# A state-space layer with a quantized gate: the stages before the recurrence become one block by chunks of 512 tokens, and u times step size moves into the recurrence

### Which function is being tuned?

```python
xn = layernorm(x)
u, gate = split(xn @ W_in.T)                      # 2048 + 2048 columns
u = silu(causal_conv4(u))                         # along the tokens
ts, B, C = split(u @ W_x.T, (64, 16, 16))         # each rms-normed
dt = softplus(ts @ W_dt.T + b_dt)                 # the step size
state = state * exp(dt * A) + (dt * u) * B        # scan over the tokens, 2048 x 16 states
y = ((state * C).sum(-1) + u * D) * silu(gate)
s = y @ W_out.T
h = silu(qlinear(xn, gate_q, A, B)) * qlinear(xn, up_q, A, B)
out = x + s * silu(qlinear(h, down_q, A, B))
```

### What does the change do?

Norm, projection, small stage and step sizes become one block that goes chunk by chunk: 64 units (chunk, tile), in order. In chunk 0 each tile of W_in is split into its fp16 parts (high on ScalarE, low now on GpSimd) and stored; in chunks 1 to 3 the parts are loaded again for each unit. The last three columns of a unit are kept for the convolution of the next chunk (halo). While a chunk is projected, the norm of the next chunk and the rms norms, step sizes and stores of the last one run between the units; the step sizes of the last chunk come behind the last unit. exp of the negative absolute value is made from 2 min(x, 0) - x instead of Abs. u times step size is made in this block for chunk 0 alone (16 tiles); for chunks 1 to 3 the recurrence loads u itself, and GpSimd multiplies it by the step size in slots 8 to 11 of the step before, 48 multiplications of 128x512 in all. The rest of the recurrence is unchanged. The diff, cut to its core:

```diff
+            xt = sb(st, "xt", [P, TPC, H])
+            xn = sb(st, "xn", [P, 2, H])
+            wraw = sb(st, "wraw", [P, 2, HK * P])
+            ww = sb(st, "ww", [P, 3, 2, HK * P], F16)
...
+            def dt_slot(w):
+                return 4 + w * 11 // 16
+            def dt_of(q):
+                return [w for w in range(DT) if dt_slot(w) == q]
+            def dt_ready(u):
+                return [(c, g) for c in range(C - 1) for g in range(G) if (c + 1) * DT + dt_slot(J * g + J - 1) == u]
...
+            LOW_AT = {60: 0, 61: 1, 62: 2}
+            LAST = DT * C
...
+                    def load_raw(w):
+                        least(sp, f_lo, w - 1)
+                        sp.dma_start(wraw[:, w % 2, :], win[w]).then_inc(f_w[w % 2], 16)
+                    def store_w(w):
+                        sp.wait_ge(f_lo, LEAD + w + 1)
+                        sp.dma_start(w_s[w], ww[:, w % 3, :, :]).then_inc(f_ws[w % 3], 16)
+                    def reload_w(u):
+                        sp.wait_ge(f_mm, LEAD + u - 2)
+                        sp.dma_start(ww[:, u % 3, :, :], w_s[u % DT]).then_inc(f_ww[u % 3], 16)
+                    def store_u(u):
+                        c, w = divmod(u, DT)
+                        sp.wait_ge(f_u, LEAD + u + 1)
+                        sp.dma_start(u_s[w // J, c, :, w % J, :], ub[:, u % 4, :]).then_inc(f_us[u % 4], 16)
+                    def store_dt(c, g):
+                        b = (c * G + g) % 2
+                        sp.wait_ge(f_dt, LEAD + c * G + g + 1)
+                        sp.dma_start(dt_s[g, c], mx[:, b, :, :]).then_inc(f_ds[b], 16)
+                    def store_bt(c):
+                        sp.wait_ge(f_ts, LEAD + c + 1)
+                        sp.dma_start(bt_s[:, c * T:(c + 1) * T], tsb[R:R + N, c % 2, :]).then_inc(f_bt, 16)
...
+                    def load_du(g):
+                        if g == 0:
+                            sp.wait_ge(f_xn, LEAD + TT)
+                            for b in range(2):
+                                sp.wait_ge(f_ds[b], LEAD + 16 * G // 2)
+                            for b in range(4):
+                                sp.wait_ge(f_us[b], LEAD + 16 * DT // 4)
+                        else:
+                            sp.wait_ge(f_ru, LEAD + 48 * g)
+                        sp.dma_start(reload[0], dt_s[g, 0]).then_inc(f_ru, 16)
+                        sp.dma_start(reload[1], u_s[g, 0]).then_inc(f_ru, 16)
+                    def store_du(g):
+                        sp.wait_ge(f_du, LEAD + g + 1)
+                        sp.dma_start(du_s[g], reload[1]).then_inc(f_ru, 16)
...
+                    for u in range(LAST + 2):
+                        c, q = place(u)
+                        if u + 2 < DT:
+                            store_w(u + 2)
+                            if u + 4 < DT:
+                                load_raw(u + 4)
+                        elif u + 2 < LAST:
+                            if u + 2 == DT:
+                                for b in range(3):
+                                    sp.wait_ge(f_ws[b], LEAD + 16 * fresh(DT - 1 - (DT - 1 - b) % 3))
+                            reload_w(u + 2)
+                        if u >= 2:
+                            store_u(u - 2)
+                        if u == 0:
+                            load_x(1)
+                        if q == 15 and 1 <= c + 1 < C - 1:
+                            load_x(c + 2)
...
+                        if c >= 1 and q == 5:
+                            store_bt(c - 1)
+                        for dc, g in dt_ready(u - 3):
+                            store_dt(dc, g)
+                        if c == C - 1 and q < 12:
+                            if q % 3 == 0:
+                                load_du(q // 3)
+                            if q % 3 == 2:
+                                store_du(q // 3)
...
+                    def weight_high(w):
+                        act.wait_ge(f_w[w % 2], LEAD + 16 * (w // 2 + 1))
+                        act.activation(wraw[:, w % 2, :], wraw[:, w % 2, :], ACT.Copy, scale=WS).then_inc(f_sc, 1)
+                        if w >= 3:
+                            act.wait_ge(f_mm, LEAD + w - 2)
+                            act.wait_ge(f_ws[w % 3], LEAD + 16 * fresh(w - 3))
+                        act.wait_ge(f_sc, LEAD + w + 1)
+                        act.activation(ww[:, w % 3, 0, :], wraw[:, w % 2, :], ACT.Copy).then_inc(f_hi, 1)
...
+                    def evict(u):
+                        act.wait_ge(f_mm, LEAD + u + 1)
+                        if u >= 4:
+                            act.wait_ge(f_cv, LEAD + 4 * (u - 3))
+                            act.wait_ge(f_hs, LEAD + min(u - 3, LAST - DT))
+                        act.activation(xp[:, u % 4, K - 1:K - 1 + T], main[u % 2][:, :], ACT.Copy, scale=1.0 / WS
+                                       ).then_inc(f_ev, 1)
+                    def tanh(u):
+                        act.wait_ge(f_cv, LEAD + 4 * (u + 1))
+                        least(act, f_u, u - 1)
+                        act.activation(eb[:, u % 2, :], xc[:, u % 2, :], ACT.Tanh).then_inc(f_e, 1)
...
+                    def relu(c, w):
+                        k = c * G + w // J
+                        act.wait_ge(f_pre, LEAD + c * DT + w + 1)
+                        if k == 0:
+                            act.wait_ge(f_bl, LEAD + 3)
+                        if k >= 2:
+                            act.wait_ge(f_ds[k % 2], LEAD + 16 * (k // 2))
+                        act.activation(mx[:, k % 2, w % J, :], misc[((DT + 1) * c + 1 + w) % 3][:, :], ACT.Relu,
+                                       bias=bd[:, w:w + 1]).then_inc(f_mx, 1)
+                    def exp(c, w):
+                        k = c * G + w // J
+                        act.wait_ge(f_nab, LEAD + c * DT + w + 1)
+                        act.activation(ab[:, k % 2, w % J, :], ab[:, k % 2, w % J, :], ACT.Exp, bias=bd[:, w:w + 1]
+                                       ).then_inc(f_ex, 1)
+                    def log(c, g):
+                        k = c * G + g
+                        act.wait_ge(f_ex, LEAD + 4 * k + 4)
+                        act.activation(ab[:, k % 2, :, :], ab[:, k % 2, :, :], ACT.Ln, bias=1.0).then_inc(f_ln, 1)
...
+                    def conv(u):
+                        c, w = divmod(u, DT)
+                        v.wait_ge(f_ev, LEAD + u + 1)
+                        least(v, f_hl, u - DT + 1)
+                        b = u % 2
+                        v.tensor_scalar(xc[:, b, :], xp[:, u % 4, 0:T], cw[:, w, 0:1], cb[:, w:w + 1],
+                                        ALU.mult, ALU.add).then_inc(f_cv, 1)
+                        for j in range(1, K):
+                            v.wait_ge(f_cv, LEAD + u * 4 + j)
+                            v.scalar_tensor_tensor(xc[:, b, :], xp[:, u % 4, j:j + T], cw[:, w, j:j + 1],
+                                                   xc[:, b, :], ALU.mult, ALU.add).then_inc(f_cv, 1)
+                    def silu(u):
+                        v.wait_ge(f_e, LEAD + u + 1)
+                        if u >= 4:
+                            v.wait_ge(f_us[u % 4], LEAD + 16 * (u // 4))
+                            v.wait_ge(f_wx, LEAD + u - 3)
+                        v.scalar_tensor_tensor(ub[:, u % 4, :], eb[:, u % 2, :], 1.0, xc[:, u % 2, :],
+                                               ALU.add, ALU.mult).then_inc(f_u, 1)
...
+                    def negative(c, w):
+                        k = c * G + w // J
+                        pre = misc[((DT + 1) * c + 1 + w) % 3]
+                        if c == C - 1:
+                            v.wait_ge(f_pre, LEAD + c * DT + w + 1)
+                            v.wait_ge(f_ds[k % 2], LEAD + 16 * (k // 2))
+                            v.tensor_scalar(mx[:, k % 2, w % J, :], pre[:, :], bd[:, w:w + 1], 0.0, ALU.add, ALU.max
+                                            ).then_inc(f_z, 1)
+                            v.wait_ge(f_z, LEAD + 4 + w + 1)
+                        else:
+                            v.wait_ge(f_mx, LEAD + c * DT + w + 1)
+                        if k == 0:
+                            v.wait_ge(f_bs, LEAD + 32)
+                        least(v, f_dt, k - 1)
+                        v.scalar_tensor_tensor(ab[:, k % 2, w % J, :], mx[:, k % 2, w % J, :], -2.0, pre[:, :],
+                                               ALU.mult, ALU.add).then_inc(f_nab, 1)
...
+                    def weight_low(w):
+                        pool.wait_ge(f_hi, LEAD + w + 1)
+                        pool.tensor_tensor(ww[:, w % 3, 1, :], wraw[:, w % 2, :], ww[:, w % 3, 0, :], ALU.subtract
+                                           ).then_inc(f_lo, 1)
+                    def dt_sum(c, g):
+                        k = c * G + g
+                        pool.wait_ge(f_ln, LEAD + k + 1)
+                        pool.tensor_tensor(mx[:, k % 2, :, :], mx[:, k % 2, :, :], ab[:, k % 2, :, :], ALU.add
```

(246 more changed lines are left out.)

556 lines of the change are left out of this document (210 added, 346 removed).

### Where does the old version spend its time?

The page is one execution under the profiler, slowest core; times in us unless marked ns, Lnnn a source line. Parts: engine busy times, 40 slices in busy tenths (PEclk is TensorE's granted clock), DMA queues, the critical chain, the costliest instruction groups (busy, mean ns, idle before and its releaser), DMA issues.

```text
span 3032.1 us, 42354 instructions
## 1 busy us (share of the span) xinstructions
PE 2781.1 (92%) x15432; PEld 1605.1 (53%) x15432; DVE 2322.8 (77%) x2464; ACT 1540.3 (51%) x2512; POOL 1894.3 (62%) x822
## 2 busy tenths in 40 slices
PE   3999996763799999999999999998999999899999
PEld 3455554321455555555555555555666666556644
DVE  6344554233799999988888888889899999999910
ACT  2222112465566666677777776765455455555400
POOL 0000000244788998888888887888677788899811
PEclk7999997655899999999999999998999999999999
DMA  3121113377545655444454544465445545766541
GB/s 114 58 71 62 62 62 91 128 270 275 182 155 176 192 156 168 148 134 154 128 154 126 159 133 146 132 204 159 130 127 146 145 136 143 240 181 182 152 122 63
DMA packets 349448, 436.95 MB, mean 144 GB/s; under 512 B 169312, under 2 KB 178912, under 8 KB 348416
## 3 DMA queue, kind: packets, MB, share of 16 engines
q1 hardware_dynamic: 349264, 434.54, 47.4%
HBM read 296.37 MB, written 138.10 MB: 143 GB/s over the span
## 4 chain that ended last, share of the span: by engine, by line
PE 44%; DVE 18%; issue 6%; DMA 4%; POOL 1%; ACT 1%; SPq 1%; DVEq 0%; POOLq 0%; ACTq 0%
DVE inj L1165 10%; PE turned L1353 9%; PE bank L1395 9%; PE bank L1397 9%; PE bank L1423 8%; DVE ysum L1183 6%; PE bank L1471 6%; PE back L1437 2%; DMA gs_s<-work 1%; PE bank L1406 1%; DVE work L1219 1%; DMA h_s<-work 1%; DMA work<-in_wout 1%; POOL inj L1301 1%; PE bank L1376 1%
## 5 line engine op out<-in xcount | busy, mean ns | idle before, releaser
L1301 POOL TENSOR_TENSOR inj<-dub,bb 128x2048 f32<-128x2048 f32 x256 | 1161.2, 4536 | 312.2 <-PE turned L1353 294.6
L1165 DVE TENSOR_TENSOR_SCAN inj<-decay,carry,inj 128x512 f32<-128x512 f32 x1024 | 1284.0, 1270 | 28.5 <-POOL inj L1301 17.3
L1018 ACT ACTIVATE decay<-dtb,aneg 128x512 f32<-128x512 f32 x1024 | 704.8, 688 | 716.1 <-DVE inj L1165 710.6
L1353 PE MATMUL turned<-ident,inj 128*128 128x128 f32 x4096 | 627.2, 276 | 35.9 <-DVE inj L1165 24.4
L1353 PEld LDWEIGHTS turned<-ident,inj 128*128 128x128 f32 x4096 | 503.6, 142 | 249.6 <-DVE inj L1165 77.3
L1183 DVE SCALAR_TENSOR_TENSOR ysum<-turned,cT,ysum 128x512 f32<-128x512 f32 x721 | 528.1, 733 | 116.5 <-PE turned L1353 115.3
L1395 PE MATMUL bank<-xx,work 128*128 128x512 f16 x1408 | 534.4, 380 | 0.6 <-ACT work L1031 0.6
L1397 PE MATMUL bank<-xx,work 128*128 128x512 f16 x1408 | 534.4, 380 | 0.0
L569 POOL TENSOR_TENSOR du<-mx,du 128x2048 f32<-128x2048 f32 x16 | 86.2, 5406 | 664.5 <-DVE mx L560 664.5
L1376 PE MATMUL bank<-xx,work 128*128 128x512 f16 x1536 | 375.4, 381 | 43.4 <-POOL work L1281 43.4
L1310 POOL TENSOR_TENSOR ysum<-ysum,work 128x512 f32<-128x512 f32 x239 | 305.8, 1280 | 10.5 <-ACT work L1056 10.5
(11 more groups left out here) (135 smaller groups left out, 2947.2 us busy)
## 6 DMA issues: line engine op xcount, KB each, us to landing
bb<-bt_s SPq DMA_DIRECT2D x128, 512.0 KB, 5.7
work<-in_gu_q SPq DMA_DIRECT2D x88, 256.0 KB, 3.0
h_s<-work SPq DMA_DIRECT2D x88, 256.0 KB, 3.5
u_s<-ub SPq DMA_DIRECT2D x16, 1024.0 KB, 5.0
du<-u_s SPq DMA_DIRECT2D x16, 1024.0 KB, 6.3
dt_s<-mx SPq DMA_DIRECT2D x16, 1024.0 KB, 5.6
du_s<-du SPq DMA_DIRECT2D x16, 1024.0 KB, 4.7
dtb<-dt_s SPq DMA_DIRECT2D x32, 512.0 KB, 8.8
```

Of the source, the lines that this page charges most:

```text
L1018: act.activation(decay[j % 2][:, :], dtb[:, step % 2, j, :], ACT.Exp, scale=aneg[:, step % G * J + j, n:n + 1]).then_inc(s_dec, 1)
L1165: v.tensor_tensor_scan(inj[:, s % RING, j, :], decay[j % 2][:, :], inj[:, s % RING, j, :], carry[:, step % G * J + j, n:n + 1], ALU.mult, ...
L1301: pool.tensor_tensor(inj[:, e % RING, :, :], dub[:, step % 2, :, :], bb[:, e % 8:e % 8 + 1, :].broadcast_to([P, J, T]), ALU.mult).then_inc ...
L1353: mm = pe.transpose(turned[t % 2][:, j * P:(j + 1) * P], inj[:, s % RING, j, t * P:(t + 1) * P], ident[:, :])
```

### What were the times without the change?

| | before |
|---|---|
| median of 3 runs | 3034.5 us (3032.97 to 3039.14) |
| profiled execution, own time | 3033.94 us |
| span in the profile | 3032.1 us |
| mean granted TensorE clock | 0.944 |
| busy: PE, DVE, ACT, POOL | 2781.1, 2322.8, 1540.3, 1894.3 us |

### Did it help?

Faster: a run takes 5.3% less time than it did.

The changed kernel takes 2877.03 us (median of 4 runs) against 3035.07 us before; the ratio is 0.9474, 95% interval 0.9461 to 0.9487: 158 us, or 5.3%, faster. One of the four runs took 2921.65 us at a granted clock of 0.937, against 0.981 to 0.984 in the other three (2872.27 to 2881.23 us), and the ratio leaves this slow run out. The profiled execution took 2872.82 us, its span is 2871.0 us.

A forecast was written before the change was run, and what follows sets the result against it. The prediction took TensorE to bound the fused block: 42 + 463 + 55 = 560 us instead of about 760, so 200 us less, with 12 us charged to the recurrence. It forecast 2847 us, range 2810 to 2900.

The forecast's parts named there:

- The main cause: Ahead of the recurrence: serial stages move between TensorE's projection units, so it can start at 560 us instead of about 760.
- the sum of the block's stages: Time until the recurrence can load its data: 42 + 463 + 55 = 560 us, 200 us less than before.
- Norm of the first chunk: Norm of chunk 0 ahead of the first unit, claimed to take about 42 us.
- The 64 units: Fused block: TensorE's 390 us of projection plus 43 us of step-size products and some 30 us of other work, 463 us.
- VectorE's work of some 5 us per unit: In the units: convolution, norm and step sizes on VectorE take some 5 us, under TensorE's about 7.2 us.
- the 48 step-size products: Between the units: three quarters of about 114 us at clock 0.50, so 43 us at full clock.
- The part behind the last unit: Behind the last unit: rms norm, 16 step sizes, the last sums and stores, about 55 us.
- The recurrence was charged 12 us: In the recurrence: GpSimd's 48 multiplications, 61 us of work, fall nearly all into idle time; 12 us charged.
- The idle time of GpSimd before inj: In the recurrence: 312 us, nearly all behind TensorE's turn; the ring of four lets GpSimd run ahead.
- The rival: In the units: stalls drop TensorE's clock to 0.50, 463 us become about 926, time about 3,310 us; slower 0.04.
- 273 GB/s and the wait for wd: Step sizes before: TensorE 61% busy at clock 0.50, DMA moving 273 GB/s, TensorE waiting 63.6 us for wd.

### Why was the prediction right in direction and 30 us too low?

**The main cause was seen.** The kernel is 158 us faster (ratio 0.9474, 0.9461 to 0.9487) because the serial stages ahead of the recurrence moved beneath the projection's TensorE work. Outside the projection norm, small stage and step sizes took 378 us before (norm 88, small stage 84, step sizes 206) and take 100 us after (32 ahead of the first of the 64 units of one chunk and one tile, 68 behind the last), while the projection with what it now carries grew from 382 to 494 us: 166 us less before the recurrence can load its data. Of these, 112 us are idle time of TensorE (177 us before, 64 after) and 54 us are busy time that it no longer needs (583 and 530), most of it in the step-size products, whose matmuls took 1.06 us each at a granted clock of 0.50 before and take 0.63 us now, most of them in the units at 0.99. That fusion and not the smaller traffic is the main part was shown by doing each alone: the fused block with u times step size still made ahead and stored took 2917.99 us (4.0% faster than before), the four blocks with only u times step size moved took 3001.62 us (1.2%). The two add up to what both gave. The bytes that the DMA queue moved say the same: 467.51 MB in the fused block with the round trip kept, 409.38 MB in the four blocks without it, 434.54 MB before and 446.54 MB after, so the changed kernel is faster although it moves more.

**The step that failed: the sum of the block's stages.** The time until the recurrence can load its data was added up as norm of the first chunk, 64 units and the part behind the last unit, 42 + 463 + 55 = 560 us; measured were 32 + 494 + 68 = 594 us.

- Norm of the first chunk, 42 us: measured 32 us, over-sized by 10.
- The 64 units, 463 us, from the statement that VectorE's work of some 5 us per unit stays under TensorE's 7.2: measured 494 us. TensorE was busy 475 us, 12 more than the sum, and idle for 19, of which 15.9 were waits for VectorE's u. Part of the 12 is that the 48 step-size products between the units took 49.9 us, where 43 were forecast because twice the clock was to halve their time. VectorE had the time on the mean (it was busy 6.0 us per unit, still under TensorE's 7.4), but not at the moment: an operation of 0.55 or 0.75 us that met a 4.5 us sum or product on GpSimd took up to 5.0 us, and the convolution's mean rose to 1060 ns. The prediction counted each engine's own durations, 0.6 to 0.75 us, and left out that two engines hold each other up. With GpSimd's sums and products in the block cut to an eighth of the columns, VectorE was busy 5.1 us per unit, the units took 476 us with TensorE busy for 468 and idle for 8, and the kernel took 2853.7 us. The two kernels part at the first of these sums: up to 200 us they are 1 us apart, at the last unit 17.7. So about 18 of the 31 us are this standstill: 11 us of idle time and 7 us of TensorE's busy time, whose granted clock is 1.00 in that run and 0.99 in the changed kernel. The other 13 us, 5 busy and 8 idle, stay in that run.
- The part behind the last unit, 55 us: measured 68. The sum put only rms norm, step sizes, sums and stores there, but five of the eight low-rank products (120 matmuls, 39.4 us of TensorE's work) were also left for it, and TensorE was busy for 47 of the 68 us. What it would be without them wasn't tried.

**The recurrence was charged 12 us and took 3.5 longer.** From the first inj (u times step size by B, on GpSimd) to the end it took 2263.9 us before and 2267.4 after; with the 48 multiplications left out it took 2263.6. The idle time of GpSimd before inj, 312 us, did absorb 61 us of work, as forecast, and fell to 257 us. What the multiplications cost is a few us at most: other profiles of the same stretch without them reach 2268.5 us, and with them 2270.5.

**The rival did not come.** The strongest way to a slower kernel was that the finer units would let the clock fall to the 0.50 that the step sizes had. In the units the granted clock was 0.99, with TensorE busy for 96% of the time; in the fused block with u times step size made ahead, where TensorE was busy for 92%, it was 0.95. From 400 to 450 us the clock was 0.93 with TensorE busy for 46.2 of the 50 us, and 1.00 with GpSimd's sums and products cut and TensorE busy throughout. Another dip, 0.86 from 75 to 100 us with TensorE busy for 20.6 of the 25, stays open: with the sums cut it was 20.8 us there, at clock 1.00.

**The step sizes were not bound by DMA to the extent that 273 GB/s and the wait for wd (the weights of their products) in the trace before suggested.** With only u times step size moved, so that three quarters of the round trip were gone, the wait for wd fell from 63.6 to 3.8 us, but the block from 206 to 166 us only: TensorE's 112 us at clock 0.50 and the chain of product, activations and sum stayed.

Taken together, the forecast had 34 us too little ahead of the recurrence and 8 too much in it: 26 us, which is what the profiled execution (2872.82 us) lies above the 2847 us predicted; the median lies 30 above. That the sum missed by no more is in part luck, as the norm's 10 us and the recurrence's 8 us too many stand against the 31 and 13 us that the units and the part behind them lacked.

### What carries over to other kernels?

When serial stages have different limits, interleave them in chunks beneath the one that an engine fills; the gain to expect is the time outside that stage less its own work on the bounding engine at the clock that it has there, less a head and a tail that stay exposed, and the tail holds all that was put off to it. Before placing long GpSimd operations beside VectorE work that feeds the bounding engine, look at the operands: here sums and products of 4.5 us cost about 20 us of the kernel in the fused block, while 61 us of GpSimd work cost a few us at most in the recurrence, where most of VectorE's operations read one operand from PSUM. There GpSimd also had 312 us of idle time, so how much of the difference is the operands' was not tried by itself.

### What did the runs show of the hardware?

VectorE operations with two tensor operands in SBUF (the convolution, silu's product) and the tensor_scalar from SBUF to SBUF stood still for the rest of a GpSimd tensor_tensor, 0.75 us becoming up to 5.0 us and 0.55 us up to 4.4. The scans of the recurrence, with decay in PSUM and inj in SBUF, ran beside GpSimd at 1268 to 1280 ns on the mean in every run, whether or not GpSimd had the extra multiplications, and the longest of the 1024 in the changed kernel took 1339 ns. The Trainium skill, "SBUF — State Buffer", section "Who interferes with whom", describes this as an exclusive lock on the ports that VectorE shares with GpSimd, held for a whole instruction; the trace agrees: a tensor_scalar that started 0.4 us into a GpSimd sum, at 468.1 us, ended 0.3 us behind it, at 472.45 us.
